# An attention unit reordered around its row dispatch

**Profile.** One profiled execution on the slowest core, in us unless ns is written; L12 is line 12 of the kernel. 1 busy time (PEld: TensorE's weight loads), 2 busy tenths in 40 slices (PEclk: granted clock), 3 DMA queues, 4 the chain that ended last, 5 costly groups with the idle time before them and its releaser, 6 DMA issues.

```text
span 488.8 us, 12750 instructions
## 1 busy us (share of the span) xinstructions
PE 351.9 (72%) x4555; PEld 286.4 (59%) x4555; DVE 310.0 (63%) x809; ACT 217.8 (45%) x440; POOL 217.4 (44%) x343
## 2 busy tenths in 40 slices
PE   3668795873977838858663308999999999989800
PEld 2456663752645617546451206988989989877600
DVE  5478896693975956927743534666776666644426
ACT  2664635263255443542221203666666666554400
POOL 5102047244462462532646550556665665665410
PEclk9889777596775976655755557999999999999965
DMA  7003031031300310200000042112222222111049
GB/s 266 26 1 111 2 109 41 6 114 38 109 30 18 109 44 17 73 33 1 24 23 26 28 125 53 53 57 66 62 68 62 63 63 60 55 52 37 10 162 354
DMA packets 25676, 32.40 MB, mean 66 GB/s; under 512 B 3718, under 2 KB 19340, under 8 KB 25616
## 3 DMA queue, kind: packets, MB, share of 16 engines
q1 hardware_dynamic: 21296, 23.11, 15.0%
q0 software_dynamic: 4320, 8.47, 5.3%
HBM read 19.81 MB, written 12.21 MB: 66 GB/s over the span
## 4 chain that ended last, share of the span: by engine, by line
issue 26%; DVE 20%; PE 15%; POOL 14%; ACT 9%; another core or an unknown queue 7%; DMA 4%; SPq 2%; POOLq 1%; DVEq 0%; ACTq 0%
POOL by_token L490 11%; DVE w_lo L792 4%; DVE Pm L716 4%; PE scores L970 3%; PE bank L1012 3%; ACT Kexp L537 3%; ACT x2hat L506 3%; PE bank L986 2%; DVE Vexp L699 2%; PE bank L954 2%; POOL y_scale L485 1%; PE bank L936 1%; ACT expn L527 1%; DMA w_hi<-by_token 1%
## 5 line engine op out<-in xcount | busy, mean ns | idle before, releaser
L490 POOL DMA_INDIRECT by_token<-y_sb,y_to x71 | 83.2, 1172 | 26.5 <-issue 24.9
L906 DVE TENSOR_TENSOR Kexp<-hid,hid_hi 128x512 f16<-128x512 f32 x71 | 48.8, 688 | 52.0 <-ACT hid_hi L630 51.9
L422 POOL DMA_INDIRECT by_expert<-token_rows,rows_to x64 | 63.5, 992 | 20.4 <-issue 20.4
L970 PEld LDWEIGHTS scores<-qT,Kexp 32*128 32x128 f32 x1024 | 42.8, 246 | 25.2 <-DVE Pm L716 20.9
L970 PE MATMUL scores<-qT,Kexp 32*128 32x128 f32 (+1 forms) x1024 | 47.9, 340 | 9.7 <-DVE Pm L716 9.7
L1116 PE MATMUL bank<-w_hi,hid_hi 128*128 x284 | 52.0, 220 | 3.3 <-DVE Kexp L906 3.0
L623 ACT ACTIVATE silu<-bank 128x512 f32<-128x512 f32 x71 | 40.6, 597 | 29.5 <-PE bank L1101 28.0
L900 DVE SCALAR_TENSOR_TENSOR hid<-scores,silu 128x512 f32<-128x512 f32 x71 | 48.5, 684 | 7.7 <-PE scores L1101 7.4
L545 ACT ACTIVATE Pm<-scores 128x512 f32<-128x512 f32 x32 | 18.9, 591 | 75.3 <-PE scores L970 55.4
L716 DVE TENSOR_TENSOR Pm<-scores,causal 128x512 f32<-128x512 f32 x64 | 40.9, 680 | 16.4 <-ACT Pm L545 11.0
L1118 PE MATMUL bank<-w_hi,Kexp 128*128 x284 | 51.0, 219 | 0.0
(11 more groups left out here) (152 smaller groups left out, 764.4 us busy)
## 6 DMA issues: line engine op xcount, KB each, us to landing
w_raw<-in_w_pack_dram SPq DMA_DIRECT2D x8, 768.0 KB, 4.4
xg<-by_expert SPq DMA_DIRECT2D x31, 130.0 KB
x_all<-in_x_tok_dram SPq DMA_DIRECT2D x8, 256.0 KB, 5.0
cT<-in_ctx_t_dram SPq DMA_DIRECT2D x8, 256.0 KB, 4.5
w_hi<-by_token SPq DMA_DIRECT2D x4, 512.0 KB, 6.8
w_lo<-by_token SPq DMA_DIRECT2D x4, 512.0 KB, 7.3
out_dram<-x_all SPq DMA_DIRECT2D x8, 256.0 KB, 6.1
by_expert<-pad_row SPq DMA_DIRECT2D x9, 130.0 KB
```

What stands on the lines that cost most here:

```text
L422: pool.indirect_dma_start(by_expert, bass.IndirectOffsetOnAxis(ap=rows_to[:, s, b:b + 1], axis=0), token_rows[:, b, s, :], None).then_inc( ...
L490: pool.indirect_dma_start(by_token, bass.IndirectOffsetOnAxis(ap=y_to[:, kk, s:s + 1], axis=0), y_sb[:, kk, s, :], None, bounds_check=NT * ...
L906: dve.tensor_tensor(hid_lo[:, k % 2, slot, :], hid[:, slot, :], hid_hi[:, k % 2, slot, :], ALU.subtract).then_inc(lo_done, 1)
L970: ins = pe.matmul(scores4[:, r, j * SPAN + at:j * SPAN + at + n], Kexp[par][rows, c, 2 * j:2 * j + 2, :], qT[par][rows, c * CH:c * CH + n] ...
```

**Old kernel.**

| what | value |
|---|---|
| median of three runs | 487.82 us |
| the profiled execution's own time | 490.51 us |
| its span | 488.8 us |
| TensorE / VectorE / ScalarE / GpSimd busy | 351.9 / 310.0 / 217.8 / 217.4 us |
| VectorE, TensorE, GpSimd busy from 162.6 to 194.8 us | 23.00, 20.56, 14.78 us |
| granted TensorE clock in the same stretch | 0.79 |
| the row stores of attention, L422, 64 of them | 63.5 us, 992 ns each |
| reciprocal of Z, L709, one per unit | 3.35 us |
| first tile of the experts on TensorE | 294.34 us |

**Reference program.**

```python
# x, ctx: (32 batches, 128 tokens, 128); 16 heads of 8; 8 experts of inner width 512, top 2
h = layernorm(x)
q, k, v = h @ Wq + bq, ctx @ Wk + bk, ctx @ Wv + bv      # per head
qp, kp = elu(q) + 1, elu(k) + 1
res[t] = sum over s <= t of (qp[t] . kp[s]) * v[s]        # causal, per batch and head
x = x + (res / cumsum(qp)) @ Wo + bo
h = layernorm(x)
bids = sigmoid(h @ conf_w.T + conf_b) * wealth
top_bids, experts = top_k(bids, 2); w = softmax(top_bids)
x = x + sum over the two experts e of w[e] * (silu(h @ gate[e].T) * (h @ up[e].T)) @ down[e].T
```

**Modification.** The third and fourth score batches of a unit come ahead of most of the tail. In VectorE's list Z's scan and reciprocal, the router and the placing of rows stand together behind the fourth mask. GpSimd waits for the unit's four score batches before it issues the eight row stores, and the preparation of the token rows moves from one unit behind to two; the row numbers get two buffers, and the weights are put into the rows in a step of their own. V is computed in four products of 128 keys into one PSUM bank in place of sixteen of 64 keys into two. The core of the diff:

```diff
         region = sb("region", [P, E])
         rank = sb("rank", [P, UB, E])
         place = sb("place", [P, TOP, UB, E])
-        rows_to = sb("rows_to", [P, TOP, UB], U32)
+        rows_to = [sb(f"rows_to{i}", [P, TOP, UB], U32) for i in range(2)]
         pair_id = sb("pair_id", [P, UB, TOP])
         unit_ids = sb("unit_ids", [P, UB, TOP])
         unit_start = sb("unit_start", [P, UB, TOP])
...
                     pool.tensor_tensor(unit_start[:], unit_start[:], unit_ids[:], ALU.add).then_inc(id_next, 1)
                 for b in batches:
                     for s in range(TOP):
-                        pool.indirect_dma_start(by_expert, bass.IndirectOffsetOnAxis(ap=rows_to[:, s, b:b + 1], axis=0),
+                        pool.indirect_dma_start(by_expert, bass.IndirectOffsetOnAxis(ap=rows_to[u % 2][:, s, b:b + 1], axis=0),
                                                 token_rows[:, b, s, :], None).then_inc(dispatched, 16)
 
             def body(u, par):
                 if not last(u):
                     front(u + 1)
+                if u >= 2:
+                    tail_rows(u - 2, par)
                 if not first(u):
                     tail(u - 1)
-                if not (isinstance(u, int) and u < 2):
-                    dispatch(u - 2, range(UB // 2))
-                if not (isinstance(u, int) and u < 2):
-                    dispatch(u - 2, range(UB // 2, UB))
-                if not first(u):
+                if u >= 2:
+                    pool.wait_ge(scores_ps, UB * (u + 1))
+                    dispatch(u - 2, range(UB))
+                if last(u):
                     tail_rows(u - 1, 1 - par)
...
 
             def body(u, par):
                 off_scores(u, 0)
+                if not last(u):
+                    front_exp(u + 1, 0)
                 weights(u, par, 0)
+                off_scores(u, 1)
+                if u >= 2:
+                    tail_rows(u - 2, par)
+                if not last(u):
+                    front_norm(u + 1)
+                off_scores(u, 2)
+                if not last(u):
+                    front_copy_x(u + 1)
                 weights(u, par, 1)
-                if not last(u):
-                    front_exp(u + 1, 0)
-                    front_norm(u + 1)
-                off_scores(u, 1)
-                if not last(u):
-                    front_copy_x(u + 1)
+                weights(u, par, 2)
+                if last(u):
+                    tail_norm(u - 1, 1 - par)
+                off_scores(u, 3)
+                if not last(u):
+                    front_exp(u + 1, 1)
+                if not first(u) and not last(u):
+                    tail_norm(u - 1, 1 - par)
+                if not last(u):
                     front_keys(u + 1, 1 - par, range(2))
-                    front_exp(u + 1, 1)
-                off_scores(u, 2)
-                if not first(u):
-                    tail_norm(u - 1, 1 - par)
+                if not first(u):
+                    tail_x2(u - 1, 1 - par)
                 if not last(u):
                     front_keys(u + 1, 1 - par, range(2, 4))
                 if not first(u):
-                    tail_x2(u - 1, 1 - par)
-                weights(u, par, 2)
-                if not first(u):
                     tail_exp1(u - 1)
-                off_scores(u, 3)
-                if not first(u):
                     tail_exp2(u - 1)
+                if last(u):
                     tail_rows(u - 1, 1 - par)
 
             front_norm(0)
...
 
             def front_v(u, par):
                 dve.wait_ge(v_ps, u + 1)
-                for half in range(2):
-                    for a in range(2):
-                        rows = slice(a * CH, a * CH + CH)
-                        cs = slice(half * NCH // 2, (half + 1) * NCH // 2)
-                        src = bank[1 - half][rows, :].rearrange("p (c g a k) -> p c g a k", g=RJ, a=2, k=HD)[:, :, :, a, :]
-                        dst = Vexp[par][rows, cs, :, a * HD:(a + 1) * HD]
-                        bvv = bv_b[rows, :].rearrange("p (g a k) -> p g a k", g=RJ, a=2)[:, :, a, :]
-                        dve.tensor_tensor(dst, src, bvv.unsqueeze(1).to_broadcast([CH, NCH // 2, RJ, HD]), ALU.add).then_inc(vexp_done, 1)
+                for a in range(2):
+                    for h in range(2):
+                        rows, keys = slice(a * CH, a * CH + CH), slice(h * CH, h * CH + CH)
+                        src = bank[1][keys, :].rearrange("p (b g a k) -> p b g a k", g=RJ, a=2, k=HD)[:, :, :, a, :]
+                        dst = Vexp[par][rows, :, :, a * HD:(a + 1) * HD].rearrange("p (b h) g k -> p b h g k", h=2)[:, :, h]
+                        bvv = bv_b[keys, :].rearrange("p (g a k) -> p g a k", g=RJ, a=2)[:, :, a, :]
+                        dve.tensor_tensor(dst, src, bvv.unsqueeze(1).to_broadcast([CH, UB, RJ, HD]), ALU.add).then_inc(vexp_done, 1)
 
             def front_z(u, par):
...
                 dve.wait_ge(vexp_act, u + 1)
                 done(dve.tensor_scalar(vdiff[:], vexp[:], 1.0, None, ALU.add))
                 done(dve.reciprocal(wts[:], vdiff[:]))
+
+            def put_weights(u):
+
                 if not first(u):
                     dve.wait_ge(dispatched, 16 * UB * TOP * u)
                 dve.tensor_scalar(token_rows[:, :, 0, D], wts[:], 1.0 / WSCALE, None, ALU.mult).then_inc(weights_done, 1)
...
                 dve.tensor_tensor(before[:], before[:], chosen_sum[:], ALU.add).then_inc(before_done, 1)
                 dve.wait_ge(placing, 3 * u + 3)
                 with nc.allow_low_precision(reason="a row's number is a whole number, exact in any of the types"):
-                    dve.tensor_reduce(rows_to[:], place[:], AX_X, ALU.add).then_inc(rows_to_done, 1)
+                    dve.tensor_reduce(rows_to[u % 2][:], place[:], AX_X, ALU.add).then_inc(rows_to_done, 1)
 
             def weights(u, par, m):
...
                 if not first(u):
                     tail_o(u - 1, 1 - par)
                 if not last(u):
+                    front_v(u + 1, 1 - par)
+                mask_scores(u, 0)
+                if not last(u):
                     front_stats(u + 1, 1 - par)
                     front_aggregate(u + 1)
-                    front_v(u + 1, 1 - par)
-                mask_scores(u, 0)
+                if u >= 2:
+                    put_weights(u - 2)
+                weights(u, par, 0)
+                mask_scores(u, 1)
                 if not first(u):
                     tail_x1(u - 1)
                     tail_stats(u - 1)
                     tail_aggregate(u - 1)
+                mask_scores(u, 2)
                 if not last(u):
                     elu_k(u + 1, 1 - par)
-                mask_scores(u, 1)
-                front_z(u, par)
-                mask_scores(u, 2)
-                if not last(u):
-                    elu_q(u + 1, 1 - par)
-                weights(u, par, 0)
-                if not first(u):
-                    tail_choose(u - 1)
-                mask_scores(u, 3)
                 weights(u, par, 1)
                 weights(u, par, 2)
-                if not first(u):
+                mask_scores(u, 3)
+                if not last(u):
+                    elu_q(u + 1, 1 - par)
+                    front_z(u, par)
+                if not first(u):
+                    tail_choose(u - 1)
                     tail_weights(u - 1)
                     tail_place(u - 1)
+                if last(u):
+                    front_z(u, par)
 
             front_stats(0, 0)
             front_aggregate(0)
...
             dve.wait_ge(const_made, N_MADE)
             units(dve, body)
             tail_o(UNITS - 1, (UNITS - 1) % 2)
+            put_weights(UNITS - 2)
             tail_x1(UNITS - 1)
             tail_stats(UNITS - 1)
             tail_aggregate(UNITS - 1)
             tail_choose(UNITS - 1)
             tail_weights(UNITS - 1)
+            put_weights(UNITS - 1)
             tail_place(UNITS - 1)
...
         def _(pe):
             def front_transpose_x(u):
                 pe.wait_ge(xhat_done, UB * (u + 1))
-                pe.wait_ge(vexp_done, 4 * u + 4)
                 for b in range(UB):
                     ins = pe.transpose(bank[0][:, b * L:(b + 1) * L], xhat[:, b, :], ident[:])
                 ins.then_inc(xT_ps, 1)
 
             def front_project_k(u, par):
-                pe.wait_ge(vexp_done, 4 * u + 2)
+                pe.wait_ge(vexp_done, 4 * u + 4)
                 pe.matmul(bank[1], Wk_s, cT[par][:], start=True, stop=True).then_inc(k_ps, 1)
 
             def front_project_q(u):
...
             def front_values(u, par):
                 pe.wait_ge(ctx_loaded[par], 16 * (u // 2) + 16)
                 if not first(u):
-                    pe.wait_ge(qk_done, 2 * u)
-                for c in range(NCH):
-                    ps = bank[1 - c // 4][:, (c % 4) * P:(c % 4 + 1) * P]
-                    for a in range(2):
```

(40 more changed lines are left out.)

**Outcome.** Slower: a run takes 5.4% more time than it did.

The changed kernel takes 515.31 us (median of ten runs, 512.53 to 520.59) against 488.85 us: a ratio of 1.0542, 95% interval 1.049 to 1.0595. It is slower by 26.5 us. The ratio is of fast runs alone: two of the ten runs before, at 521.57 and 806.24 us, and the slowest one after are not in it.

The account below looks back on a forecast made before the run. No engine is full; the order of waits sets the pitch of the four-batch units. Six dispatching units gain 5.5 us each, 33 us, with nothing counted behind the loop: 488 less 33 is 455 us, range 444 to 472.

Parts of the forecast that it names:

- what the stores cost: Units of four batches: 32.4 us each with dispatch against 25.1 without; the 7.3 us difference appears to be dispatch.
- Wrong step one: Stores held until the fourth score batch: time between units' `oT` products nears 25.1 us, put at 26.8, 5.5 gained per dispatching unit.
- the 33 us: Total gain forecast in the loop of units: 5.5 us in each of the six units that dispatch.
- Wrong step two: Loop of units: the 25.1 us of the old unit without dispatch taken as the level the new order approaches.
- The way to the other side: Router chain and next scores starve in the gated stretch: pitch stays 32, expert tiles some 4 us later, 492 us; no separate chance.
- that it lacks instructions: While GpSimd issues eight row stores, TensorE lacks instructions, not data: value products needing 0.87 us run from 142.38 to 147.55 us.

**Why the prediction was wrong.**

**The main cause of the outcome is TensorE's clock.** The change puts Z's scan and reciprocal, the router, the placing of rows, `oT` and V's additions behind one another on VectorE, about eleven microseconds in which TensorE soon has nothing it may do: in the second unit, which has no stores, it stands idle for 2.13 us ahead of the rank products and 3.27 us behind them. In five of the six units with stores it has waited 4.8 to 8.2 us for ScalarE's copy of `x2T`, the router's transposed input, before that, and the clock has already fallen at the logits (1.88 us where they take 1.06 at the upper level). Then its granted clock is at the lower of its two levels, 1.2 GHz: K's product takes 2.08 us where it takes 1.12 at 2.4 GHz, the 32 score products behind it 1.99 instead of 1.12, the output projection's two steps 2.02 and 2.08 instead of 1.07 and 1.16. VectorE, which needs all of these, waits 1.4 us for weights that ScalarE prepares behind K's exponential, 1.9 us for the output projection and 0.5 to 2.0 us for the third masks.

In the kernel before, the clock falls behind the copy of `x2T` too, but there a value batch (1.51 us) and V's products (2.56 us) follow the scores, and the next value batch takes 0.87 us again. K's product ran at the full clock in three of its six units, in the changed kernel in none. Within the changed kernel, the units whose stretch from `oT` to the first store had a granted clock of 0.79 or 0.80 took 14.8 and 15.0 us there, those with 0.62 to 0.67 took 17.5 to 18.5.

Three matrix products per unit whose result nothing reads, placed in that idle time, took the changed kernel from 515.3 to 497.5 us, against about 490 before. With the stores moved behind the loop, four of them per unit took units of 27.8 to 29.1 us down to 23.9. The Trainium skill, in "TensorE: Matmul & The Clock Gate", section "What's actually happening", has the slow clock as the default, which activity releases; the traces agree, with 2.08 us behind the idle stretch and 1.12 us behind the filled one.

**Right: what the stores cost.** The prediction read 7.3 us per unit from a unit with stores against one without. With all stores behind the loop, the old order took 176.06 us over seven units instead of 218.58: 42.5 us for six units with stores, 7.1 each.

**Wrong step one: "The pitch should approach the 25.1 us without dispatch".** The prediction put the pitch at 26.8 us, 1.7 us for the stores; it was 35.2. It took the stretch behind the fourth score batch, in which the stores now stand, for one that needs little of TensorE. But the router there begins on TensorE: transposes, ScalarE's copy, logits. In five of the six units with stores the copy came 1.6 to 1.9 us behind the eighth store, though the transposes had ended 4 to 8 us before. VectorE then waited 8.2 us for the router's exponential, after its reciprocal was done. Behind the fourth scores the unit without stores took 10.9 us, one with stores 19.4. With all stores moved behind the loop, seven units of the new order took 45.2 us less, and of the old one 42.5; nothing was hidden. Issued behind the logits rather than behind the fourth scores, the same stores let the kernel take 490.6 us, though the clock stayed nearly as low (0.66 to 0.80 over the units, 0.60 to 0.78 in the changed kernel). So the stores' place is a lever as large as the clock, and with nothing hidden the 33 us could not be won; but it is not why the kernel got slower than before, since the stores' cost rose by only 2.7 us.

**Wrong step two: the order's own price was left at nothing.** The prediction took the unit without stores as it was, 25.1 us, for the floor of the new order. In the changed kernel that unit took 28.3 us, and in four runs of the same instructions 25.24 to 28.30, with the granted clock at 0.89 in the short ones and 0.78 in the long ones. With the stores behind the loop seven units took 194.48 us against 176.06 in the old order, 18.4 us more, in one run each. With the 2.7 us of the stores that is the 21.1 us that the seven units lost. The rest is the first unit, whose `oT` came at 46.08 instead of 40.28 us. There the reciprocal now stands behind the fourth mask with no stores to hide beside: with scan and reciprocal alone put back, that `oT` came at 41.46 us. Between runs it varies, from 44.39 to 47.12 us in the new order without repeats and from 40.28 to 43.16 in the old one.

**The way to the other side** that the prediction named, the router starving in the gated stretch, did happen. It held the pitch at 32 us, and so its 492 us left out the order's own price.

**The gate itself,** GpSimd's wait for the four score batches, is not to blame: without it the changed kernel took 533.75 us, since the stores then met the third and fourth scores, and ScalarE waited 10.35 us for a score batch.

**What stays open.** The loss of 26.3 us of span splits into 5.8 ahead of the first `oT`, 21.1 in the seven units and 0.6 won behind them. With TensorE kept busy, 4.6 of the first and 0.8 of the second are left, and 1.2 us behind the loop. The levers overlap (the stores moved behind the logits, alone, also brought back 25 us), so their gains aren't to be added. Of the 18.4 us of the order, 6.0 lie in the last unit, and 2.7 of these were left with TensorE kept busy in the other units. In that unit Z's scan and reciprocal stand right ahead of `oT`; with these alone put back it took 30.48 us instead of 33.10 with the stores in the loop. The old order was not run with TensorE kept busy, so what a full clock would be worth there is not known. Why TensorE issues single products while rows are stored, and why its signals arrive late then, no run here tells: that it lacks instructions, as the prediction had it, is a reading of its idle time and not shown. The Trainium skill, in "SBUF — State Buffer", section "Who interferes with whom", says that a DMA never contends with a compute engine; these traces show the delay beside indirect stores, but not where it arises.

**What to carry to other kernels.**

Before one engine's long work is gathered into a single stretch, look at what the others do meanwhile: TensorE left idle there started the next chain at half clock in this kernel, and the engine that gained an undisturbed stretch paid for it in waits. For the stores, three places in the new order were timed: beside the third and fourth scores the kernel took 533.8 us, beside the router's chain 515.3, behind its logits 490.6. So it is worth asking of each place which results of TensorE other engines still wait for there, down to the last copy. A floor read from a unit of the old order is no floor for a new one; and before one unit's time is read as the price of an order, its granted clock belongs beside it.

**What the runs showed of the hardware.**

While GpSimd issued the eight indirect stores, TensorE's products came singly from about 3 to 4 us behind the first store on. Without the gate, 18 and then 5, 3, 1 and 5 of 32 score products took 4.1 us, for work of 1.12 us. Engines that waited for TensorE's results went on microseconds after the products had ended: 4 to 8 us for the copy of `x2T` in the changed kernel, 2.9 to 4.6 us for the rank products with the gate behind the logits.

Four products of about 1 us each, placed in TensorE's idle time, made a unit 4 to 5 us shorter than the same order without them (23.9 us against 27.8 to 29.1), though TensorE then had more to do. The same 301 products of one unit stood in 25.24 and 25.25 us at a granted clock of 0.89 and in 28.11 and 28.30 us at 0.78.
